# Self attention of a decoder on one core: where weights are rounded, who rotates the last keys, and when rows are normalised

## The diff under test

Weights: ScalarE rounds the two pieces of a step behind the cast of `oT_hi` and ahead of the copies of q, no longer behind the exponentials. `LEAD` is 4, and the two pieces of v of the first four heads come ahead of the first piece of q and k. VectorE's part stays at the end of the step.

Last keys: in step 63 VectorE makes the two copies of k and the rotation by sin and the addition, in place of ScalarE and GpSimd. The copies stand ahead of mask and maximum of unit 62, the rotation behind them.

Norm: the square root of the twelve rows of the first three groups is made in step 64, their offsets behind the maximum of unit 63. ScalarE normalises rows 0 to 2 behind the exponentials of unit 63 and rows 3 to 5 at the end of step 65, VectorE rows 6 and 7 in step 64 and 8 to 11 in step 65. Behind the loop the last four rows are left, two for each engine, with a second square root. The residual addition of the last group starts when the output projection of its first two sequences is done (`half_done`).

```diff
-    PIECES = WQK[0:1] + [("v", 0), ("v", 1)]
+    PIECES = [("v", 0), ("v", 1)] + WQK[0:1]
...
-    LEAD = 3
+    LEAD = 4
+    EARLY_ROWS = B - BG
+    ROWS_OF_ACT = ((0, 1, 2), (3, 4, 5))
+    ROWS_OF_DVE = ((6, 7), (8, 9, 10, 11))
...
+                    if i == 1 and u == U - 1:
+                        continue
...
+                if u == U:
+                    act.wait_ge(norm.stats_ready, EARLY_ROWS)
+                    nc.scalar.activation(norm.root[:, 0:EARLY_ROWS], norm.stats[:, 0:EARLY_ROWS, 1], ACT.Sqrt,
+                                         bias=eps[:]).then_inc(norm.root_ready, 1)
+                for n in split_in(u):
+                    split_weights(n)
...
-                if live(u):
+                if live(u) and u < U - 1:
                     shift(1, u)
...
-                for n in split_in(u):
-                    split_weights(n)
-            norm.scalar_part(act)
+                if u == U:
+                    norm_rows(0)
+                if u == U + 1:
+                    norm_rows(1)
+            act.wait_ge(norm.stats_ready, B)
+            nc.scalar.activation(norm.root[:, EARLY_ROWS:B], norm.stats[:, EARLY_ROWS:B, 1], ACT.Sqrt,
+                                 bias=eps[:]).then_inc(norm.root_ready, 1)
+            act.wait_ge(norm.offset_ready, 2)
+            for b in (B - 2, B - 1):
+                norm_row(b)
...
+                    if u == U - 1 and b == 1:
+                        m.then_inc(half_done, 1)
...
+                if u == U - 1:
+                    dve.wait_ge(rotated[1], u)
+                    nc.vector.tensor_copy(moved[1][0:HD // 2], qk_ps[1][HD // 2:HD])
+                    nc.vector.tensor_copy(moved[1][HD // 2:HD], qk_ps[1][0:HD // 2]).then_inc(shifted[1], 1)
...
+                if u == U - 1:
+                    to = moved[1].rearrange("p (b t) -> p b t", b=BG)
+                    dve.wait_ge(shifted[1], U)
+                    nc.vector.tensor_tensor(to, to, sin[:, None, :].to_broadcast([P, BG, P]), ALU.mult).then_inc(turned[1], 1)
+                    dve.wait_ge(turned[1], U)
+                    dve.wait_ge(scaled[1], U)
+                    nc.vector.tensor_tensor(qT[1][u % 2][:], qT[1][u % 2][:], to, ALU.add).then_inc(rotated[1], 1)
                 for n in split_in(u):
                     split_weights(n)
+                if u == U:
+                    find_offset(0, EARLY_ROWS, 1)
+                    norm_rows(0)
+                if u == U + 1:
+                    norm_rows(1)
...
-                    dve.wait_ge(wo_done, u - 2)
+                    if g == NBG - 1:
+                        dve.wait_ge(half_done, 1)
+                    else:
+                        dve.wait_ge(wo_done, u - 2)
                     for b in range(BG):
+                        if g == NBG - 1 and b == 2:
+                            dve.wait_ge(wo_done, u - 2)
...
-            norm.vector_part(dve, aggregated=True)
+            find_offset(EARLY_ROWS, B, 2)
+            for b in (B - 4, B - 3):
+                norm_row(b)
```

More of the change, by code:

```diff
@@ L237, in self_attention @@
     o_made, oT_copied, oT_split, wo_done, added, zero_ready = room.sems("o_made oT_copied oT_split wo_done added zero_ready")
+    half_done = room.sem("half_done")
     SCALE = float(1.0 / np.sqrt(HD))
     WQK = [("qk", h) for h in range(H)]
-    PIECES = WQK[0:1] + [("v", 0), ("v", 1)]
+    PIECES = [("v", 0), ("v", 1)] + WQK[0:1]
     for u in range(1, H):
@@ L332, in shift, with norm_row, norm_rows @@
                 nc.scalar.copy(moved[i][HD // 2:HD], qk_ps[i][0:HD // 2]).then_inc(shifted[i], 1)
+            def norm_row(b):
+                row = X[:, b * D:(b + 1) * D]
+                nc.scalar.activation(row, row, ACT.Identity, scale=norm.rstd[:, b:b + 1],
+                                     bias=norm.offset[:, b:b + 1]).then_inc(norm.normed, 1)
+            def norm_rows(n):
+                act.wait_ge(norm.offset_ready, 1)
+                for b in ROWS_OF_ACT[n]:
+                    norm_row(b)
             copy_xT(0, 0, v_ps)
@@ L470, in split_xT, with find_offset, norm_row, norm_rows @@
                                         ALU.subtract).then_inc(xT_split, 1)
+            def find_offset(lo, hi, count):
+                dve.wait_ge(norm.root_ready, count)
+                nc.vector.reciprocal(norm.rstd[:, lo:hi], norm.root[:, lo:hi]).then_inc(norm.rstd_ready, 1)
+                dve.wait_ge(norm.rstd_ready, count)
+                nc.vector.scalar_tensor_tensor(norm.offset[:, lo:hi], norm.stats[:, lo:hi, 0], -1.0, norm.rstd[:, lo:hi],
+                                               ALU.mult, ALU.mult).then_inc(norm.offset_ready, 1)
+            def norm_row(b):
+                row = X[:, b * D:(b + 1) * D]
+                nc.vector.tensor_scalar(row, row, norm.stats[:, b, 0:1], norm.rstd[:, b:b + 1],
+                                        ALU.subtract, ALU.mult).then_inc(norm.normed, 1)
+            def norm_rows(n):
+                for b in ROWS_OF_DVE[n]:
+                    norm_row(b)
             nc.vector.memset(eps[:], EPS)
```

## The program it belongs to

```python
qkv = einsum('bnd,ed->bne', x, w_qkv);  q, k, v = split(qkv, 3)   # 16 heads of 128
q, k = rope(q, k)                        # t * cos + rotate_half(t) * sin
scores = einsum('bhnd,bhkd->bhnk', q, k) / sqrt(128)
scores = where((j > i - 64) & (j <= i), scores, -inf)
out = einsum('bhnk,bhkd->bhnd', softmax(scores), v)
y = einsum('bni,di->bnd', out, w_o)
x = layernorm(x + y)                     # (x - mean) / sqrt(var + 1e-5)
```

## Baseline

| | us |
|---|---|
| median of three runs | 1725.47 (1723.6 to 1728.2) |
| profiled execution | 1723.69 |
| its span, first to last instruction | 1721.9 |
| busy: PE, DVE, ACT, POOL | 1453.4, 1110.8, 984.1, 720.6 |
| self attention, by the first instructions of the next stage | 0 to about 592.9 |

### Its profile

How to read it: one execution, slowest core, us unless ns; L and a number is a source line. 1 busy time by engine, 2 the same in 40 slices (tenths; PEclk the granted TensorE clock), 3 DMA queues, 4 the chain that set the end, 5 groups by cost and what they waited for, 6 DMA issues and landing times. The chain is left out here.

```text
span 1721.9 us, 30329 instructions
## 1 busy us (share of the span) xinstructions
PE 1453.4 (84%) x9462; PEld 1157.8 (67%) x9462; DVE 1110.8 (65%) x2791; ACT 984.1 (57%) x2393; POOL 720.6 (42%) x636
## 2 busy tenths in 40 slices
PE   6879999999999559999987899996965667999980
PEld 5767888888888425555546666665655656999980
DVE  4555656666665567777735633336469985888877
ACT  4766666666666417777765334332448775555551
POOL 3554666665556221111100046652215303666653
PEclk9999999999999759999996799998787856999995
DMA  3111000000000153223205158863100053999967
GB/s 131 53 49 50 1 1 2 1 1 1 1 1 1 34 155 77 69 73 81 62 2 165 46 158 227 231 150 98 50 1 1 1 205 96 279 279 280 280 210 244
DMA packets 83330, 165.61 MB, mean 96 GB/s; under 512 B 11969, under 2 KB 54737, under 8 KB 80881
## 3 DMA queue, kind: packets, MB, share of 16 engines
q1 hardware_dynamic: 67680, 131.87, 25.2%
q0 software_dynamic: 15072, 31.76, 7.0%
q10 hardware_dynamic: 432, 0.20, 0.0%
HBM read 129.75 MB, written 33.51 MB: 95 GB/s over the span
## 5 line engine op out<-in xcount | busy, mean ns | idle before, releaser
L302 POOL TENSOR_TENSOR all_ctx<-all_ctx,A_sin 128x512 f32<-128x512 f32 x128 | 165.4, 1292 | 233.2 <-ACT all_ctx L332 233.2
L841 DVE TENSOR_REDUCE B_negmax<-bank 128x2 f32<-128x512 f32 x256 | 165.2, 688 | 49.6 <-PE bank L763 46.8
L690 ACT ACTIVATE B_pr<-bank 128x512 f32<-128x512 f32 x256 | 147.8, 602 | 69.3 <-PE bank L754 67.1
L331 ACT COPY all_ctx<-bank 64x512 f32<-64x512 f32 x128 | 74.7, 583 | 180.5 <-DVE A_qT L495 177.4
L2353 PE MATMUL bank<-F_t,F_w 128*128 128x128 f32 x1264 | 155.9, 277 | 0.4 <-ACT F_t L2248 0.4
L2353 PEld LDWEIGHTS bank<-F_t,F_w 128*128 128x128 f32 x1264 | 149.2, 194 | 0.8 <-issue 0.8
L763 PE MATMUL bank<-B_KS,B_QS 128*128 128x256 bf16 x512 | 104.3, 289 | 17.8 <-DMA B_QS<-spread 14.3
L185 PE MATMUL bank<-A_xT_hi,A_wqk_hi 128*128 128x512 f32 x256 | 108.4, 424 | 11.1 <-DVE A_wqk_lo L464 11.1
L754 PE MATMUL bank<-B_QS,B_KS 128*128 128x256 bf16 x512 | 99.1, 277 | 11.4 <-DMA B_QS<-B_shift 6.7
L483 DVE RECIPROCAL A_inverse<-A_total 128x4 f32<-128x4 f32 x64 | 11.1, 174 | 150.7 <-ACT all_ctx L359 150.7
L2185 POOL DMA_INDIRECT all_ctx<-rows,F_index x79 | 76.9, 974 | 72.1 <-DVE F_index L2467 48.3
(11 more groups left out here) (427 smaller groups left out, 4262.8 us busy)
## 6 DMA issues: line engine op xcount, KB each, us to landing
F_w<-in_m_wb SPq DMA_DIRECT2D x79, 514.0 KB, 5.0
C_lines<-in_f_wb SPq DMA_DIRECT2D x18, 608.0 KB, 5.1
BC_up<-in_f_wb SPq DMA_DIRECT2D x14, 608.0 KB, 4.5
spread<-B_part SPq DMA_DIRECT2D x16, 384.0 KB, 2.8
c_acc<-C_zero SPq DMA_DIRECT2D x2, 2304.0 KB
BC_down<-in_f_wb SPq DMA_DIRECT2D x7, 608.0 KB, 5.2
all_ctx<-in_wqk SPq DMA_DIRECT2D x16, 256.0 KB, 3.1
F_w_all<-in_m_w SPq DMA_DIRECT2D x1, 4096.0 KB, 12.6
```

The costliest lines, as they stand in the source:

```text
L302: nc.gpsimd.tensor_tensor(to, to, sin[:, None, :].to_broadcast([P, BG, P]), ALU.mult).then_inc(turned[i], 1)
L690: nc.scalar.activation(pr[h % (2 * HB)][:], s_ps[h % 2][:], ACT.Exp).then_inc(p_ready, 1)
L841: nc.vector.tensor_reduce(negmax[:, :, g], m_ps[g % 2][:], AX.X, ALU.max, negate=True).then_inc(max_ready, 1)
```

## Timing with the edit

| | before, us | after, us |
|---|---|---|
| median | 1726.66 (1723.6 to 1728.2) | 1696.38 (1693.66 to 1696.79) |
| profiled execution (span) | 1723.69 (1721.9) | 1696.71 (1694.9) |

The account below looks back on a forecast made before the run. VectorE was taken as one link of a ring of waits, not the bound by its work. Weights 19.7, start 3.5 and last units 2.4 make 25.6 us off 1723.69: 1698.1, as a median 1700, range 1691 to 1713.

Parts of the forecast that it names:

- The waits for roundings: Units 2 to 15: VectorE's low parts no longer wait for ScalarE, roundings cost nothing; 19.7 us gained, upper end 23.8.
- That step: Units with weights: low parts sometimes miss GpSimd's first product, giving 9.07 us units among 7.71; 8.30 taken as mean.
- The lock of the two engines: VectorE with two SBUF inputs and GpSimd exclude each other per instruction, so filling VectorE's idle time is not free.
- The start: Up to unit 2's maximum: four pieces ahead, v first, and no rounding waits in units 1 and 2; 3.5 us, between 1 and 5.
- The last units: End of the stage: last keys on VectorE, earlier normalisation, half wait; 2.4 us gained, between 0.5 and 3.5.
- the term was 0.4: Last keys on VectorE: last scores start 0.5 us behind the transposes; gain 0.4 us, between -0.5 and +0.6.
- the 0.9 us: Last scores: full-unit pace would give 0.9 us more; not counted, as TensorE's idle time ahead of them stays.
- the term of 0.8: ScalarE's three normalised rows ahead of the cast of unit 62's output make its low part 0.8 us late, and two output projections.
- The first: Rival: low parts always miss GpSimd's first product, each unit with weights takes 9.07 us; 13.6 us gained, 1712; chance 0.14.
- The second: Rival: pieces not there at the step's head or low parts wait as before, units stay at 9.9 us; 1722; chance 0.07.
- The third: Rival: VectorE loses a second GpSimd instruction per unit with weights, units of 10.43 us; slower, 1731; chance 0.04.
- The fourth: Rival: each table load in the last units keeps ScalarE another 1.28 us; gain 1.4 us less, 1701.5; chance 0.05.

Follow-up runs that it names:

- the held addition: Against the changed kernel: from unit 14 on GpSimd's addition of the keys waits for VectorE's division of the unit before; 1678.04 us, ratio 0.9727.
- the run with later low parts: Against the changed kernel: two short VectorE row maxima ahead of the low parts in each step with weights; 1703.75 us, ratio 0.9864.
- last units alone: Changed kernel with piece order, LEAD and place of the roundings set back, keeping last keys, early norm and half wait; 1725.46 us, ratio 1.0006.
- held in most steps: Changed kernel, GpSimd's key addition waiting for the division from unit 14 except steps 18, 34, 50; ScalarE's norm rows 0 to 2 later; 1675.44 us, ratio 0.9702.

## Review

### Why the prediction came out as it did

**The waits for roundings** went as forecast, and the roundings cost nothing at the head of ScalarE's step: no wait of VectorE on them, and unit 2 to unit 15 gains 24.34 us. The term was 19.7, and its upper end 23.8; the difference of 4.64 us is the step that failed.

**That step** is the sentence "As scores so slip by 0.28 a unit against the shift, a low part sooner or later misses the end of the first product", with the units of 9.07 that followed from it and the mean of 8.30. No unit of 9.07 came. The scores do not slip: maximum and low parts follow the scores (the mask waits for them 0.61 to 0.63 us in units 5 to 11), and the scores follow GpSimd's last addition. The trace shows the low part at the same gap of GpSimd in all of these units. Where the miss did come, in unit 3, the unit took 7.93: the price of 9.07 was wrong as well as the frequency, for a division that ends 0.55 us behind GpSimd's last addition did not make the unit longer by itself. That the ring adjusts itself in this way is argued from the trace; no run moved the scores alone. That the order of the two engines is what shortens a unit is shown for the later units (the held addition); for the units with weights it is taken over from there. A second error goes the same way: in a unit without a miss I had the first low part wait for GpSimd's first product until 3.1 us into the unit. In units 5 to 11 it takes 0.68 us and waits for nothing; only unit 4 was as I had it, and took 8.42. And TensorE's need was put at 7.99, the later unit less one idle time of 0.32; its work in a unit is 7.82 at most.

**The lock of the two engines**, the rule that spoke against the change, holds. The Trainium skill (SBUF — State Buffer, section Who interferes with whom) says that a VectorE instruction with two SBUF inputs and a GpSimd instruction that reads SBUF exclude each other, the second to issue waiting until the first has finished; in the run with later low parts both VectorE's low part and its division end 0.54 to 0.55 us behind GpSimd's, which agrees. The conclusion that work on VectorE would therefore cost time did not follow: delaying GpSimd was part of the gain, since what mattered was which of the two came last.

**The start** gave 3.66 of 3.5. GpSimd's rotated keys of unit 0 were done at 23.42 (forecast 23.2). But the run with the roundings moved alone had 2.91 of it already (44.35 - 41.44); the fourth piece and the order are 0.75, where I had put 0.6 and the wait at 20.24.

**The last units** gave 2.07 of 2.4, and the steps of the sum show partly cancelling errors. The timeline of after, all engines:

```profile
537.39 0.69 DVE L546 COPY all_ctx<-bank 64x512 f32<-64x512 f32 x1
...
542.39 1.28 ACT L362 ACT_TABLE_LOAD   x1
...
542.90 0.66 PE L463 MATMUL bank<-all_ident,all_ctx 128*128 128x128 f32 x4 [3.11 <-DVE all_ctx L532]
...
543.40 1.06 PE L470 MATMUL bank<-A_kT,A_qT 128*128 128x128 f32 x8
...
543.69 0.30 ACT L362 ACTIVATE A_root<-A_stats,all_eps 128x12 f32<-128x12 f32 x1
...
544.49 1.28 ACT L381 ACT_TABLE_LOAD   x1
...
545.94 0.40 ACT L381 ACTIVATE all_ctx<-all_ctx,A_negmax 128x128 f32<-128x128 f32 x1 [0.17 <-DVE A_negmax L554]
...
549.56 0.69 DVE L535 TENSOR_TENSOR A_oT_lo<-bank,A_oT_hi 128x512 fp32r<-128x512 f32 x1 [1.04 <-ACT A_oT_hi L359]
...
552.21 1.91 PE L486 MATMUL bank<-all_ctx,A_v 128*128 128x128 f32 x8
...
560.62 1.09 ACT L342 ACTIVATE all_X<-all_X,A_offset,A_rstd 128x256 f32<-128x256 f32 x2 [0.44 <-DVE A_offset L507]
```

- VectorE's copies take 0.69 and 0.68 us; 0.6 was taken, between 0.18 and 0.68. The scores start 0.5 us behind the transposes, as forecast. From the maximum of unit 61 they start 0.27 us earlier than before (543.40 - 529.71 = 13.69 against 571.75 - 557.79 = 13.96); the term was 0.4.
- The scores took 1.06 us, not the 2.00 of the earlier trace rows that I had left in place. What came late instead was the product of unit 63 with v, 1.91 us. So the 0.9 us came and was lost again one step later, with the clock (last section).
- Of the two table loads only the second nearly counts: it ends at 545.77 and the exponentials start at 545.94, 0.17 us from being delayed. The Trainium skill (ScalarE: Activation LUTs, section What ACT_TABLE_LOAD costs) adds a drain to the load, 2.66 us a switch with it; here the square root starts at 543.69, 0.02 us behind the load's end (542.39 + 1.28 = 543.67), so the measurement decides against it in this place.
- oT's low part of unit 62 comes at 549.56, some 2 us behind the exponentials, as forecast. For the rows ahead of the cast and what follows from them the sum had put down 0.8 us. The last low part of oT (unit 63) came 9.56 us behind the maximum of unit 63 instead of 7.19, 2.37 later. Half of that is not the rows: with the last units alone, where the product with v ran at full speed, it came at 8.33, 1.14 later. The table compares five traces: what the scores and the product with v of unit 63 took, and the last stretch in two parts, up to the maximum of unit 63 and behind it.

| | scores | product with v | unit 61 to unit 63 | unit 63 to the end |
|---|---|---|---|---|
| before | 2.00 | 1.06 | 16.72 | 17.35 |
| after | 1.06 | 1.91 | 15.51 | 16.49 |
| last units alone | 1.91 | 1.06 | 16.77 | 15.27 |
| addition held | 1.91 | 1.91 | 15.57 | 16.48 |
| held in most steps, rows 0 to 2 later | 1.06 | 1.05 | 14.31 | 15.29 |

- With the product at full speed the end is 15.27 us behind the maximum with the rows ahead of the cast and 15.29 with the rows behind it, and 16.48 to 16.49 where the product was slow. So the term of 0.8 measured 1.14, and a slow product, which the sum left out, came to 1.2 on top; moving the rows behind the cast shows no gain of its own at the end. The step from 32.05 to 29.6 us is no price of the rows either: 1.26 us of it lie ahead of the maximum of unit 63, before any of the moved rows runs, and go with the scores; the other 1.19 goes with the product. Whether the moved rows kept the clock up at the product stays open (TensorE's timeline of the scores, addition held, then held in most steps):

```profile
525.65 1.91 PE L472 MATMUL bank<-A_kT,A_qT 128*128 128x128 f32 x8
```
```profile
522.32 1.06 PE L471 MATMUL bank<-A_kT,A_qT 128*128 128x128 f32 x8
```

- The wait for half of the projection gave 0.71 (from oT's low part to the first residual addition 1.76 us instead of 2.47), forecast 0.7; the rest from there to the end 2.52, forecast 2.5. The load of the next context was not a bound.

**The rivals.** The first (9.07 in every unit, 1712) fell: even with the collision forced, a unit is 8.41 and the kernel 1703.75, and unit 3 of after, which met it, took 7.93. The second (it does not do what it says) fell with the waits. The third (10.43 a unit, slower) fell: VectorE never lost two of GpSimd's instructions in a row. The fourth (a longer table load, 1701.5) fell with the square root at 543.69.

### What to carry to other kernels

Where two engines exclude each other, look at which of them ends the ring, not at how much both have to do: work in front of the wrong one can shorten the loop, and a wait that fixes the order (here GpSimd's addition behind VectorE's division, 18 us in two lines) does it better than a chance order. A step that lies behind something unrelated on its engine, as a rounding behind the exponentials, is worth moving before anything larger: two moved lines were nearly the whole gain. Before a microsecond at the end of a stage is put down to an edit, look at TensorE's clock there: here it hid or made up differences of 1.2 us. When an engine's idle time is gone, take work from it: if the pace does not move, a ring of the same length stands behind it.

### What the hardware showed that had not been expected

- A VectorE instruction that comes at the short gap between two of GpSimd's (89.41, the gap 89.44 to 89.52) runs at once, 0.68 us, and GpSimd's next one is stretched, 1.29 to 1.72. Two instructions of 96 columns on VectorE did not delay GpSimd at all (1.28 us), two of 384 with one-byte output did (1.62). Where the line between them lies, and whether the columns or the type of the output draw it, stays open.
- A table load stands ahead of the wait of its activation: in after it runs from 544.49, before the maximum that the exponentials wait for, and so hides in the wait.
- TensorE's clock fell in the last units both before and after, and at another place. Windows of 4 us, columns as above; after:

```profile
551.00:555.00 4.00, 3.12 (x17) 2.82 (x15) 0.77 (x3) 1.32 (x4) 0.00 (x0) 0.57 0.00 0
```

Before:

```profile
571.00:575.00 4.00, 3.48 (x18) 3.29 (x16) 1.29 (x3) 0.58 (x1) 0.65 (x1) 0.60 0.00 0
```

Granted are 0.57 and 0.60 of full speed, so most of both stretches runs at the lower level of 1.2 GHz. Before, this followed an idle time of TensorE of 2.70 us and took the scores of unit 63 (2.00 us); after, an idle time of 3.11 us ended in scores at full speed (1.06), and the fall took the product with v instead (1.91). With the addition held in every later step both fell (1.91 each, granted 0.50); held in most steps neither did (granted 1.00), behind the same idle time of 2.64 us ahead of the transposes. What decides it was not tested.
